# Attention stage: one-hot matrices made one group ahead, node sums and block additions one group later

**Profile.** How to read it: one execution, slowest core, us unless ns; L and a number is a source line. 1 busy time by engine, 2 the same in 40 slices (tenths; PEclk the granted TensorE clock), 3 DMA queues, 4 the chain that set the end, 5 groups by cost and what they waited for, 6 DMA issues and landing times. The chain is left out here.

```text
span 29831.7 us, 294521 instructions
## 1 busy us (share of the span) xinstructions
PE 13941.6 (47%) x65171; PEld 13225.7 (44%) x65172; DVE 11715.7 (39%) x26884; ACT 5681.8 (19%) x18021; POOL 17107.9 (57%) x17490
## 2 busy tenths in 40 slices
PE   1333333333333357777433333333333358888887
PEld 1233323333333357777433333333333347777777
DVE  1376511111111145555211111111111159999999
ACT  6411222100000011111000000000000025555554
POOL 2677766366666620000366666666666667777777
PEclk8555555555555577777555555555555568888888
DMA  1111111322222210000000000200000032222223
GB/s 44 15 15 14 15 14 15 24 58 58 59 58 59 59 32 20 19 20 20 13 11 12 11 12 11 11 13 11 11 12 11 11 33 50 50 50 50 50 50 47
DMA packets 1840283, 855.51 MB, mean 29 GB/s; under 512 B 1295920, under 2 KB 1624849, under 8 KB 1839380
## 3 DMA queue, kind: packets, MB, share of 16 engines
q0 software_dynamic: 532480, 382.75, 9.8%
q1 hardware_dynamic: 1307008, 471.30, 7.1%
q10 hardware_dynamic: 692, 0.49, 0.0%
HBM read 757.65 MB, written 96.92 MB: 29 GB/s over the span
## 5 line engine op out<-in xcount | busy, mean ns | idle before, releaser
L937 POOL DMA_INDIRECT hop_far<-hop_rows,hop_index x6656 | 6280.0, 944 | 7187.6 <-issue 6005.5
L973 PE MATMUL hop_total<-hop_far,hop_hot 128*128 128x32 f32 x13312 | 3127.2, 376 | 6433.4 <-issue 3640.6
L973 PEld LDWEIGHTS hop_total<-hop_far,hop_hot 128*128 128x128 f32 x13312 | 3080.7, 322 | 6481.2 <-issue 6479.8
L743 POOL DMA_INDIRECT weighted_far<-in_x_dram,weighted_rows x3328 | 3410.8, 1025 | 2052.5 <-issue 1475.5
L952 DVE TENSOR_TENSOR hop_hot<-hop_iota,local_of_edge 128x512 f32<-128x512 f32 x1664 | 1092.8, 688 | 8405.0 <-DMA rows_by_src<-push_row,push_index 7087.8
L1048 POOL DMA_INDIRECT rows_by_src<-push_row,push_index x3328 | 3186.4, 957 | 1741.3 <-issue 1520.7
L2048 POOL DMA_INDIRECT conv_far<-conv_rows x3328 | 3174.6, 954 | 1050.5 <-issue 810.1
L2156 PE MATMUL conv_radial_a<-radial,conv_hidden 128*128 128x256 f32 x6656 | 2893.2, 523 | 792.3 <-DVE conv_products_b L2275 562.9
L1097 PE MATMUL push_near<-far_rows_sb,push_turned 128*128 x6656 | 1689.4, 436 | 3218.2 <-DVE push_turned L1075 1750.3
L826 PE MATMUL weighted_total<-weighted_message,weighted_hot 128*128 128x33 f32 x6656 | 1569.7, 399 | 3450.7 <-issue 1621.5
L1097 PEld LDWEIGHTS push_near<-far_rows_sb,push_turned 128*128 128x128 f32 x6656 | 1601.5, 327 | 3306.1 <-issue 3304.6
(11 more groups left out here) (250 smaller groups left out, 20408.4 us busy)
## 6 DMA issues: line engine op xcount, KB each, us to landing
push_line<-local_by_group SPq DMA_DIRECT2D x832, 256.0 KB
hop_far<-hop_rows,hop_index POOLq DMA_INDIRECT x6656
conv_weights<-weight_by_group SPq DMA_DIRECT2D x832, 128.0 KB
att_far<-rows_by_src SPq DMA_DIRECT2D x880, 80.0 KB
weighted_far<-in_x_dram,weighted_rows POOLq DMA_INDIRECT x3328
rows_by_src<-push_row,push_index POOLq DMA_INDIRECT x3328
conv_far<-conv_rows POOLq DMA_INDIRECT x3328
weighted_rows<-edges_by_dst SPq DMA_DIRECT2D x1664, 8.0 KB
```

The lines of the kernel that those rows point to most:

```text
L743: pool.indirect_dma_start(far[s][:, j, :], None, table, bass.IndirectOffsetOnAxis(ap=rows[s][:, j, 0:1].bitcast(I32), axis=0)).then_inc(ga ...
L937: pool.indirect_dma_start(far[s][:, j, :], None, table, bass.IndirectOffsetOnAxis(ap=index[s][:, j:j + 1], axis=0)).then_inc(gathered[s], 16)
L973: last = pe.matmul(total[:].rearrange("p n c -> p (n c)")[:, bass.ds(at[s * HALVES + j // COLUMNS] * F, F)], hot[s][:, j, :], far[s][:, j, ...
```

**Old kernel.**

- time, median of 3: 29652.48 us (29636.92 to 29660.63)
- profiled execution: 29833.74 us, span 29831.7 us
- PE, PEld busy: 13941.6 us (47%), 13225.7 us (44%)
- DVE, ACT, POOL busy: 11715.7 us (39%), 5681.8 us (19%), 17107.9 us (57%)
- granted clock, mean: 0.611

**Reference program.**

```python
hp = jnp.einsum('nf,hfo->hno', h, w)
e = a_src[:, src] + a_dst[:, dst] + fc_b[0]
e = jax.nn.leaky_relu(e, negative_slope=0.2)
seg_max = jax.ops.segment_max(e.T, src, num_segments=n)
e = jnp.exp(e - seg_max.T[:, src])
seg_sum = jax.ops.segment_sum(e.T, src, num_segments=n)
att = e / seg_sum.T[:, src]
msg = att[:, :, None] * hp[:, dst, :]
agg = jax.vmap(lambda m: jax.ops.segment_sum(m, src, num_segments=n))(msg)
out = agg.mean(axis=0) + bias
```

**Modification.** VectorE makes the one-hot matrix of group s+1 and the local nodes of s+2 at the start of step s, then the messages of s-2, the scores of s-1 and, now, the addition of s-4. TensorE transposes s, spreads the terms of s-1 and sums s-3. The one-hot matrices have eight buffers; the four new ones are slices of a tile that this path did not use.

```diff
--- before.py
+++ after.py
@@ -1403,7 +1403,7 @@
         message_ready, part_ready, part_free = sem("message_ready", 2), sem("part_ready", 2), sem("part_free", 2)
         own = sem("vector_steps", 1)[0]
         cleared = sem("cleared", 1)[0]
-        b_hot = sb("b_hot", [P, PER, P], F32, SLOTS)
+        b_hot = sb("b_hot", [P, PER, P], F32, SLOTS) + [masked[0][:, q] for q in range(SLOTS)]
         b_local = sb("b_local", [P, PER], F32, SLOTS)
         b_turned = sb("b_turned", [P, PER * P], F32, SLOTS)
         b_score = sb("b_score", [P, 2, PER, HEADS], F32, SLOTS)
@@ -1641,13 +1641,13 @@
                 dve.sem_inc(part_free[c], 1)
 
             def local_node(i, s):
-                dve.wait_ge(gathered[s], (i + 1) * 16)
-                return step(dve.tensor_scalar(b_local[s % SLOTS][:], far[s][:, :, SRC_AT],
+                dve.wait_ge(gathered[s % SRC_DEEP], (i + s // SRC_DEEP + 1) * 16)
+                return step(dve.tensor_scalar(b_local[s % SLOTS][:], far[s % SRC_DEEP][:, :, SRC_AT],
                                               first_node[:, bass.ds(i * SRC_DEEP + s, 1)], None, ALU.subtract))
 
             def one_hot(s):
 
-                dve.tensor_tensor(b_hot[s % SLOTS][:], spread(k.iota[:], 1, PER),
+                dve.tensor_tensor(b_hot[s % SRC_DEEP][:], spread(k.iota[:], 1, PER),
                                   spread(b_local[s % SLOTS][:], 2, P), ALU.is_equal).then_inc(b_hot_ready[s % SLOTS], 1)
 
 
@@ -1690,55 +1690,67 @@
                 sums = k.attention[:, bass.ds(at * (HEADS * W), HEADS * W)]
                 return step(dve.tensor_tensor(sums, sums, part[s % 2][:, 0:HEADS * W], ALU.add))
 
-            def one_group(i, s, groups, at):
-
-                if groups > 2:
+            def one_group(i, s, first, last, at, n_local):
+
+                if not (last and s == SRC_DEEP - 1):
+                    if n_local:
+                        wait(n_local)
+                    one_hot(s + 1)
+                n_local = None
+                if not (last and s >= SRC_DEEP - 2):
+                    n_local = local_node(i, s + 2)
+                if not (first and s < 2):
                     messages(i, s - 2)
-                n_local = local_node(i, s)
-                if groups > 2:
+                scored = not (first and s < 1)
+                if scored:
+                    n_raw = raw_score(i, s - 1)
+                if not (first and s < 2):
                     free_far(i, s - 2)
-                if groups > 1:
-                    n_raw = raw_score(i, s - 1)
-                wait(n_local)
-                one_hot(s)
-                if groups > 1:
+                if scored:
                     wait(n_raw)
                     n_leaky = leaky_score(s - 1)
-                if groups > 1:
+                if at is not None:
+                    n_added = accumulate(i, s - 4, at)
+                if scored:
                     wait(n_leaky)
                     n_less = less_bound(s - 1)
-                if groups > 3:
-                    n_added = accumulate(i, s - 3, at)
-                if groups > 1:
                     wait(n_less)
                     dve.sem_inc(b_terms_read[(s - 1) % SLOTS], 1)
                     cap_score(s - 1)
-                if groups > 3:
+                if at is not None:
                     wait(n_added)
-                    dve.sem_inc(part_free[(s - 3) % 2], 1)
+                    dve.sem_inc(part_free[s % 2], 1)
+                return n_local
 
             def one_turn(i, first, last):
                 steps.restart()
-                at = [None, None, None, *bins(0, SRC_DEEP - 3)] if first else bins(i * SRC_DEEP - 3, SRC_DEEP)
+                at = [None] * 4 + [*bins(0, SRC_DEEP - 4)] if first else bins(i * SRC_DEEP - 4, SRC_DEEP)
+                n_local = None
                 for s in range(SRC_DEEP):
-                    one_group(i, s, groups=min(s + 1, SLOTS) if first else SLOTS, at=at[s])
+                    n_local = one_group(i, s, first, last, at[s], n_local)
                 wait()
 
+            local_node(0, 0)
+            wait()
+            one_hot(0)
+            local_node(0, 1)
+            wait()
             turns(dve, SRC_PASSES, one_turn)
 
             steps.restart()
             i, s = SRC_PASSES - 1, SRC_DEEP - 1
+            messages(i, s - 1)
             wait(raw_score(i, s))
             wait(leaky_score(s))
             wait(less_bound(s))
             dve.sem_inc(b_terms_read[s % SLOTS], 1)
             cap_score(s)
-            at = bins(i * SRC_DEEP + SRC_DEEP - 3, 3)
-            for s in range(SRC_DEEP - 3, SRC_DEEP):
-                if s > SRC_DEEP - 3:
+            at = bins(i * SRC_DEEP + SRC_DEEP - 4, 4)
+            for n in range(4):
+                wait(accumulate(i, s - 3 + n, at[n]))
+                dve.sem_inc(part_free[n % 2], 1)
+                if n == 0:
                     messages(i, s)
-                wait(accumulate(i, s, at[s - (SRC_DEEP - 3)]))
-                dve.sem_inc(part_free[s % 2], 1)
 
         def bounded_tensor(pe):
             def turn_hot(i, s):
@@ -1746,7 +1758,7 @@
                 b = s % SLOTS
                 pe.wait_ge(b_hot_ready[b], turn(i, s, SLOTS))
                 for j in range(PER):
-                    last = pe.transpose(masked_ps[:, b, j * P:(j + 1) * P], b_hot[b][:, j, :], k.ident[:])
+                    last = pe.transpose(masked_ps[:, b, j * P:(j + 1) * P], b_hot[s % SRC_DEEP][:, j, :], k.ident[:])
                 last.then_inc(b_hot_in_psum[b], 1)
 
             def bins(first, n):
@@ -1767,25 +1779,24 @@
                 pe.wait_ge(b_message_ready[b], turn(i, s, SLOTS))
                 pe.wait_ge(part_free[s % 2], turn(i, s, 2))
                 for j in range(PER):
-                    last = pe.matmul(part[s % 2][:, 0:HEADS * W], b_hot[b][:, j, :], b_message[b][:, j, :],
+                    last = pe.matmul(part[s % 2][:, 0:HEADS * W], b_hot[s % SRC_DEEP][:, j, :], b_message[b][:, j, :],
                                      start=(j == 0), stop=(j == PER - 1))
                 last.then_inc(b_part_ready[b], 1)
 
             def one_turn(i, first, last):
                 at = [None, *bins(0, SRC_DEEP - 1)] if first else bins(i * SRC_DEEP - 1, SRC_DEEP)
                 for s in range(SRC_DEEP):
+                    turn_hot(i, s)
                     if not (first and s < 1):
                         spread_terms(i, s - 1, at[s])
-                    turn_hot(i, s)
-                    if not (first and s < 2):
-                        sum_nodes(i, s - 2)
-
+                    if not (first and s < 3):
+                        sum_nodes(i, s - 3)
 
             for s in range(SLOTS // 2, SLOTS):
                 pe.sem_inc(b_terms_read[s], 1)
             turns(pe, SRC_PASSES, one_turn)
             spread_terms(SRC_PASSES - 1, SRC_DEEP - 1, bins(SRC_PASSES * SRC_DEEP - 1, 1)[0])
-            for s in range(SRC_DEEP - 2, SRC_DEEP):
+            for s in range(SRC_DEEP - 3, SRC_DEEP):
                 sum_nodes(SRC_PASSES - 1, s)
 
         def bounded_scalar(act):
```

**After the run.** New time over old: 0.9568, so faster.

| | before | after |
|---|---|---|
| time, median | 29654.9 us | 28400.01 us |
| ratio, 95% interval | 1 | 0.9568 [0.9553, 0.9583] |
| profiled execution, span | 29831.7 us | 28425.0 us |
| attention, first to last local-node operation | 10714.6 to 14378.4, 3663.8 us | 10599.6 to 13034.4, 2434.8 us |

The kernel became 4.3% faster, 1,255 us by the medians. The attention stage lost 1,229 us, so it holds practically the whole gain; the rest of the difference between the two profiled spans lies in stages that the change does not touch, where the kernel before happened to run longer in its profiled execution than in its timed ones.

The account below looks back on a forecast made before the run. PE was taken to bound attention closely, at 2.47 us a group at the full clock. With about 34% of groups at the half clock, the mean of 4.17 becomes 3.25 us, 810 us less: 28,840 us, range 28,450 to 29,200 us.

Parts of the forecast that it names:

- The ring and its idle times: Attention stage: a ring between PE and VectorE sets 3.34 us a group; PE's 0.87 us and VectorE's 0.87 + 0.23 us go.
- That the node sums a group later matter: PE in attention: terms are taken ahead of the node sums, whose messages are a group old; no size of its own.
- What bounds the group afterwards: Attention group at the full clock: PE bounds closely at 2.47 us; VectorE needs 2.24 us and a little more.
- The pace at the full clock, loop's turn included: Attention group at the full clock: 3.54 us becomes 2.67 us, with 0.2 us a group for the loop's gap.
- The pace at the half clock: Attention group at the half clock: 5.2 us becomes 4.36 us.
- The share of groups at the half clock: Attention groups at PE's half clock: about 38% before, taken as about 34% after, giving a mean of 3.25 us.
- The predicted 810 us: Attention stage: gain over 880 groups at 0.92 us less each.
- The rival named in the prediction: Loop's gap keeps PE at the half clock throughout: 3,840 us for the stage, about 29,825 us in all; slower, chance 0.05.

**Why the prediction had the ring right and the gain too small.**

The main cause: before the change, PE and VectorE waited for each other in a ring, since a group's one-hot matrix was made only behind the messages and scores that themselves waited for PE and ScalarE. Making the matrix a group ahead (with the transposes put first on PE) opened the ring. At the full clock a group went from 3.34 to 2.40 us. With this part alone the kernel took 28,614 us where the kernel before, measured beside it, took 29,602 us, and the attention stage shrank by 1,042 of the 1,229 us that the whole change brought. With the whole change also came fewer groups at TensorE's half clock, and that is what the prediction had too small. By an estimate worked out below, the faster pace brought 915 us and the clock 317 us.

Step by step:

- **The ring and its idle times: right.** The prediction said that PE's 0.87 us and VectorE's 0.87 + 0.23 us per group were waits of a ring and would go. At the full clock they went, in all groups. At the half clock PE's went too (it is busy 4.00 of 4.00 us); VectorE waits there for PE's spread terms, 1.88 us in one group, since PE is the slower engine at that level.
- **That the node sums a group later matter: right, as the second half.** They do nothing to the ring alone: with the later sums only, the period stayed 3.34 us and PE's idle time 0.87 us (29,519 us in all, 0.25% less). On top of the matrices made ahead they take away a wait for the messages of the same step (0.28 us in every other group, 1.07 us behind the loop's turn) and bring 187 us more of the stage (2,622 to 2,435 us, one profiled execution each).
- **What bounds the group afterwards: missed, at small cost.** The prediction had PE bound the group at 2.47 us, the old period less the idle time. PE's matmuls repeat after 2.23 us when nothing stops them, and VectorE, put at 2.24 us and a little more, needs 2.40 us; the little more, left without a figure, is 0.16 us. So at the full clock the two stand the other way round. An added VectorE operation of 0.60 us moved the period to 3.00 us, which shows that VectorE bounds there. The Trainium skill, in "VectorE: DVE Perf Modes", section "The TRN2 errata — SBUF-src ops pay a fixed extra latency per instruction", gives (N + 151) / 0.96 ns for an fp32 tensor_tensor add, 691 ns at 512 elements; the trace agrees, with 0.68 to 0.69 us for the one-hot operation, a tensor_tensor that compares.
- **The pace at the full clock, loop's turn included: too slow by 0.15 us.** 2.67 us were predicted. From the mean of 2.78 us a group, with 14.6% of the groups at the half clock (next item) and 4.32 us, follow (2.78 - 0.146 x 4.32) / 0.854 = 2.52 us. VectorE's 2.40 us stand in it for 2.47, and each turn of the loop costs VectorE only 1.15 us and not 1.7. With 85% of the groups at the full clock that is 0.13 us x 880 = 113 us. The pace at the half clock, 4.36 us predicted, was 4.32 us. The old one was read as 5.0 us a group without the turn, from a window of 8 us, and was 5.25 us; with that the prediction's own sum gives an old share of 33% in place of 38%.
- **The share of groups at the half clock: the step that failed.** It was carried over nearly unchanged, 38% before and 34% after. The time at the half clock (43% before, 22.7% after), times the mean length of a group, over its length at that clock, gives the share of groups: it fell from 0.43 x 4.18 / 5.25 = 35% to 0.227 x 2.78 / 4.32 = 15%. At the predicted paces that is 0.194 x (4.36 - 2.67) x 880 = 288 us, the largest part of the miss. The predicted 810 us and these two terms make 1,211 us, against 1,229 us measured in the stage.

Why the share fell is shown in part. In the kernel before, the granted clock went from 1.0 (2.4 GHz) to 0.5 (1.2 GHz) behind the idle time at the turns of the loop, about 1.4 us on PE. The timeline of the kernel before at such a fall, then two windows at the half clock (busy us of PE, PEld, DVE, ACT, POOL, then the granted clock), the second in a short stretch:

```profile
11095.97 1.05 PE L1761 MATMUL att_hot_ps<-node_terms,att_b_turned 128*128 x8 [1.41 <-issue]
11097.89 0.66 PE L1749 MATMUL att_masked_ps<-ident,att_b_hot 128*128 128x128 f32 x4 [0.87 <-DVE att_b_hot L1650]
11098.39 1.87 PE L1770 MATMUL att_part<-att_b_message,att_b_hot 128*128 128x132 f32 x8
11100.05 1.72 PE L1761 MATMUL att_terms_ps<-node_terms,att_b_turned 128*128 x8
11102.63 1.11 PE L1749 MATMUL att_masked_ps<-ident,att_b_hot 128*128 128x128 f32 x4 [0.87 <-DVE att_b_hot L1650]
11103.54 1.96 PE L1770 MATMUL att_part<-att_b_message,att_b_hot 128*128 128x132 f32 x8
...
11104.00:11140.00 36.00, 29.82 (x136) 28.87 (x136) 15.03 (x54) 4.68 (x14) 0.00 (x0) 0.50 0.07 16
11170.00:11176.00 6.00, 5.13 (x27) 5.04 (x26) 2.39 (x9) 1.40 (x4) 0.00 (x0) 0.51 0.06 14
```

The node sums take 1.87 us in place of 1.07 us from 11098.39 on, and the ring's 0.87 us of idle time is still there in each slow group. PE is busy 29.82 of 36 us, 83%, and stays at the half clock for 44 us, over more than a whole turn of the loop. Such stretches of 34 or 44 us made up most of the time at the half clock. In the changed kernel PE has no idle time between its groups at the half clock (4.00 of 4.00 us) and is back at the full clock after 10.2 us each time; the fall comes only at every second turn. Stretches of 34 or 44 us were seen only in the two kernels whose PE idles 0.87 us in each slow group, this one and the one with the later sums alone.

A run that filled the idle time supports this: the kernel before with three more, unused matmuls per group in PE's idle time kept its period (3.33 us) but ran at a granted clock of 0.96 in place of 0.78 and took 29,222 us, 380 us less; its time at the half clock was 8%, with no stretch over 6.8 us. By an estimate from the measured shares, the change's 1.40 us per group divide into 1.04 us from the faster pace at either level (915 us in all; 3.61 to 2.52 us at the full clock, turns included, and 5.25 to 4.32 us at the half) and 0.20 x (4.32 - 2.52) = 0.36 us from fewer groups at the half clock (317 us).

But idle time at the half clock is not the whole account. In the kernel before, 19 of 27 stretches ended after 6.8 us with the same 0.87 us in them (5.13 of 6 us busy in the window above), while the changed kernel's last 10.2 us with almost none (PE is busy 9.49 of 10 us from 12020 us on, all but the end of the loop's gap). And with the matrices made ahead but the sums not later, PE was less busy (856 of 1,000 us against 940), yet only 14% of the time was at the half clock, in 42 stretches of 3.4 us, against 23% with the whole change. No run shows a rule by which the 15% could have been foretold.

The Trainium skill, in "TensorE: Matmul & The Clock Gate", section "HAM oscillation — how this bites in real kernels", tells of a kernel whose DMA waits of about 3 to 5 us between bursts of matmuls put the array back to the half clock in each pass. The trace of before agrees in the pattern, with a fall behind nearly every turn of the loop (27 in 1,000 us), though the wait there is only 1.4 us. Idle time at the full clock was borne, though: with VectorE slowed to 3.00 us per group, PE was busy 15.49 of 20 us at a granted clock of 1.00.

The rival named in the prediction, that the loop's gap would hold PE at the half clock throughout, fell: PE's gap is nearly as long as before (1.3 us on average against 1.4) and starts a fall at half as many turns. What stays open is why the later sums alone had fewer of the long stretches (34% of the time at the half clock against 43%), why they have more time at the half clock on top of the matrices made ahead (23% against 14%), and what decides between a stretch of 6.8 and one of 44 us in the kernel before; no run separated these.

**What to carry to other kernels.**

Where two engines both show the same idle time in each group (here 0.87 us) and each names the other, look for the product that one makes late and the other needs first, and make it a group ahead; then look once more for waits on something made in the same step. When the granted clock is below 1 and a change moves PE's idle time, do not carry the old share at the half level over: here that term alone was 288 us. Let the range span from the old share to the full clock throughout, since the share did not follow PE's busy time from run to run. The period less the waits is only a rough figure for an engine's own pace, when two engines are close: it gave 2.47 us for PE and 2.24 us for VectorE, which then took 2.23 and 2.40 us.

**What the runs showed of the hardware.**

- Work added to PE can shorten the time: three unused matmuls per group in its idle time took the granted clock from 0.78 to 0.96 over 1,000 us and the kernel from 29,602 to 29,222 us.
- PE's busy share alone does not tell its level. At the half clock PE was busy 83% for 36 us (29.82 of 36) and was not raised, but other stretches with the same idle time per group ended after 6.8 us; at the full clock it was busy 77% for 20 us (15.49 of 20) and was not lowered.
- The stretches at the half clock took few lengths: 6.8, 34 and 44 us before, 10.2 us after, 3.4 us with the matrices ahead alone, 3.4 and 6.8 us with the added matmuls, 3.4 to 10.2 us with the added VectorE operation. In the changed kernel PE was busy nearly throughout (9.49 of 10 us).
- PE's matmuls of a group, with work always waiting, repeated after 2.23 us at the full clock and 4.32 us at the half clock.
